# Self-attention weighs the values of four token tiles at once, one in each column group

## The diff under test

Weighing waits until four tiles (a group) have their probabilities placed, in four `own` matrices. Then for each head four matmuls follow one another, one of each tile, each in its own column group. A group is done in four quarters of four heads, each in a PSUM bank of its own in turn, and two quarters stand behind unit 0 and two behind unit 1 of every second block. The last group comes behind the last block. ScalarE moves a quarter out of all 128 partitions at once. The placing of sample blocks 2 and 3 goes from VectorE to GpSimd. The values have four buffers in place of two; the weight pieces lie in the memory of `own[2]` and `own[3]`, which are zeroed once the weights are split. The small `act_spare` activation is gone, and the blocks are unrolled instead of looped.

```diff
+    TOGETHER = 4
+    GROUPS = BLOCKS * T // TOGETHER
+    QUARTERS = H // 4
...
-        own = [mem.sbuf(f"own{i}", [P, H, P]) for i in range(2)]
+        own = [mem.sbuf(f"own{i}", [P, H, P]) for i in range(TOGETHER)]
+
+        piece = [own[2 + j // 2][:, j % 2 * H // 2:(j % 2 + 1) * H // 2, :].rearrange("p h w -> p (h w)")
+                 .rearrange("p (c n) -> p c n", c=MC) for j in range(RING)]
...
-        ps_o = stack.enter_context(nc.psum_tensor("s_ps_o", [P, 2, BANK], F32))
+        ps_o = mem.banks("ps_o", 2)
...
+        def finished_group(n):
+
+            return n // 2 - 1 if n % 2 == 0 and n >= 2 else None
...
-                def weigh(i, k, t, half):
...
-                    for h in range(half * H // 2, (half + 1) * H // 2):
-                        done = pe.matmul(ps_o[quadrant((T * k + t) % 4), h // 4 % 2, h % 4 * P:(h % 4 + 1) * P],
-                                         v_sb[k % 2][:, t, h * D:(h + 1) * D], own[t][:, h, :],
-                                         start=True, stop=True)
+                def weigh(group, quarter):
+                    at = QUARTERS * group + quarter
+                    if quarter == 0:
+                        pe.wait_ge(own_by_act, 2 * TOGETHER * (group + 1))
+                        pe.wait_ge(own_by_pool, 2 * TOGETHER * (group + 1))
+                    if at >= 2:
+                        pe.wait_ge(out_copied, at - 1)
+                    for h in range(4):
+                        head = 4 * quarter + h
+                        for i in range(TOGETHER):
+                            v = v_sb[(T * group + i // T) % 4]
+                            done = pe.matmul(ps_o[quarter % 2][quadrant(i), h * P:(h + 1) * P],
+                                             v[:, i % T, head * D:(head + 1) * D], own[i][:, head, :],
+                                             start=True, stop=True)
                     done.then_inc(out_ready, 1)
...
+                for n in range(BLOCKS):
+                    follows = n + 1 < BLOCKS
+                    group = finished_group(n)
                     if follows:
-                        x_transposes(i, k + 1)
+                        x_transposes(n + 1)
                     for t in range(T):
...
+                        score(n, t)
+                        for u in range(3):
+                            if follows:
+                                unit(n + 1, 3 * t + u)
+                            if group is not None and t == 0 and u < 2:
+                                weigh(group, 2 * u)
+                                weigh(group, 2 * u + 1)
+                for quarter in range(QUARTERS):
+                    weigh(GROUPS - 1, quarter)
...
-                def regroup(i, k, t, half):
...
+                def regroup(group, quarter):
+                    act.wait_ge(out_ready, QUARTERS * group + quarter + 1)
                     act.activation(
...
+                        mixed[:, group, :, :].rearrange("p (b n) q -> p n b q", n=H)[:, 4 * quarter:4 * quarter + 4],
+                        ps_o[quarter % 2][:, :].rearrange("p (n b q) -> p n b q", b=BT, q=Q),
                         ACT.Copy).then_inc(out_copied, 1)
...
+                def place(n, t):
+                    tile = T * n + t
+                    pool.wait_ge(probs_turned, tile + 1)
+                    if tile >= TOGETHER:
+                        pool.wait_ge(out_ready, QUARTERS * (tile // TOGETHER))
+                    for b in (2, 3):
+                        pool.tensor_copy(own[tile % TOGETHER][quadrant(b), :, quadrant(b)],
+                                         probs_t[quadrant(b), :, :]).then_inc(own_by_pool, 1)
+                        pool.wait_ge(own_by_pool, 2 * tile + b - 1)
```

More of the change, by code:

```diff
@@ L1273, in self_attend @@
         mem = Memory(nc, stack, "s")
-        piece = [mem.sbuf(f"piece{i}", [P, MC, PW]) for i in range(RING)]
         w_hl = mem.pair("w", [P, MC, 3 * M])
@@ L1281, in self_attend @@
         qk_t = [mem.sbuf(f"qk_t{i}", [P, 2 * HG, W]) for i in range(2)]
-        v_sb = [mem.sbuf(f"v_sb{i}", [P, T, M]) for i in range(2)]
+        v_sb = [mem.sbuf(f"v_sb{i}", [P, T, M]) for i in range(4)]
         scores = mem.sbuf("scores", [P, H, Q])
@@ L1291, in self_attend @@
         spare = mem.sbuf("spare", [P, 1])
-        act_spare = mem.sbuf("act_spare", [P, 4 * T])
-        own = [mem.sbuf(f"own{i}", [P, H, P]) for i in range(2)]
+        own = [mem.sbuf(f"own{i}", [P, H, P]) for i in range(TOGETHER)]
+        piece = [own[2 + j // 2][:, j % 2 * H // 2:(j % 2 + 1) * H // 2, :].rearrange("p h w -> p (h w)")
+                 .rearrange("p (c n) -> p c n", c=MC) for j in range(RING)]
         ps_m = mem.banks("ps_m", 2)
         ps_s = stack.enter_context(nc.psum_tensor("s_ps_s", [P, 4, BANK], F32))
-        ps_o = stack.enter_context(nc.psum_tensor("s_ps_o", [P, 2, BANK], F32))
+        ps_o = mem.banks("ps_o", 2)
         piece_in = [mem.sem(f"piece_in{i}") for i in range(RING)]
@@ L1323, in self_attend, with kept @@
         own_by_act = mem.sem("own_by_act")
-        own_by_dve = mem.sem("own_by_dve")
+        own_by_pool = mem.sem("own_by_pool")
         out_ready = mem.sem("out_ready")
         out_copied = mem.sem("out_copied")
[L1331 to L1344, removed]
         def quadrant(b):
             return slice(b * Q, (b + 1) * Q)
-        def kept(k, u):
+        def kept(n, u):
             if u < HG:
-                return qk_t[k % 2][:, 2 * u:2 * u + 2, :]
-            return v_sb[k % 2][:, u - HG, :]
+                return qk_t[n % 2][:, 2 * u:2 * u + 2, :]
+            return v_sb[n % 4][:, u - HG, :]
         def in_bank(u):
@@ L1364, in _ @@
                         sp.wait_ge(w_lo, j - RING + 1)
-                    sp.dma_start(piece[j % RING][:, :, :],
+                    sp.dma_start(piece[j % RING],
                                  wqkv_t.rearrange("(c p) n -> p c n", p=P)[:, :, j * PW:(j + 1) * PW]
@@ L1370, in _, with x_transposes @@
             def _(pe):
-                def x_transposes(i, k):
+                def x_transposes(n):
                     for t in range(T):
-                        pe.wait_ge(x_normed, tile(i, k, t) + 1)
-                        if within(i, k - 1):
-                            pe.wait_ge(qkv_by_act if t == 0 else qkv_by_dve, UNITS // 2 * (2 * i + k))
+                        pe.wait_ge(x_normed, T * n + t + 1)
+                        if n >= 1:
+                            pe.wait_ge(qkv_by_act if t == 0 else qkv_by_dve, UNITS // 2 * n)
                         for c in range(MC):
@@ L1379, in x_transposes, with unit @@
                         done.then_inc(xt_ready, 1)
-                def unit(i, k, u):
-                    b = 2 * i + k
-                    if not within(i, k - 1):
+                def unit(n, u):
+                    if n == 0:
                         pe.wait_ge(w_lo, u + 1 if u < PV else PIECES)
                     if u == 0:
-                        pe.wait_ge(xt_lo, T * (b + 1))
+                        pe.wait_ge(xt_lo, T * (n + 1))
                     if u >= 2:
-                        pe.wait_ge(qkv_by_act if u % 2 == 0 else qkv_by_dve, UNITS // 2 * b + u // 2)
+                        pe.wait_ge(qkv_by_act if u % 2 == 0 else qkv_by_dve, UNITS // 2 * n + u // 2)
                     if u < HG:
@@ L1401, in unit, with score @@
                     done.then_inc(qkv_ready, 1)
-                def score(i, k, t):
-                    n = tile(i, k, t)
+                def score(n, t):
                     if t == 0:
[L1406 to L1410, removed]
+                        pe.wait_ge(qkv_by_act, UNITS // 2 * (n + 1))
+                        pe.wait_ge(qkv_by_dve, UNITS // 2 * (n + 1))
+                    if n > 0 or t > 0:
+                        pe.wait_ge(scores_by_act, 2 * (T * n + t))
+                        pe.wait_ge(scores_by_dve, 2 * (T * n + t))
                     for g in range(HG):
@@ L1413, in score @@
                             done = pe.matmul(ps_s[:, h, g * P:(g + 1) * P],
-                                             qk_t[k][quadrant(h), g, t * P:(t + 1) * P],
-                                             qk_t[k][quadrant(h), HG + g, t * P:(t + 1) * P],
+                                             qk_t[n % 2][quadrant(h), g, t * P:(t + 1) * P],
+                                             qk_t[n % 2][quadrant(h), HG + g, t * P:(t + 1) * P],
                                              start=True, stop=True)
@@ L1433, in weigh @@
                     done.then_inc(out_ready, 1)
-                x_transposes(0, 0)
+                x_transposes(0)
                 for u in range(UNITS):
-                    unit(0, 0, u)
-                def stage(i, k):
-                    follows = within(i, k + 1)
+                    unit(0, u)
+                for n in range(BLOCKS):
+                    follows = n + 1 < BLOCKS
+                    group = finished_group(n)
                     if follows:
```

(210 more changed lines are left out.)

## The program it belongs to

```python
def _L0_attn_ref(query, key, value, Wqkv, Wproj, bproj):
    ...
    nh, hn = (NH, HN)            # 16 heads of 32
    ...
    attn = jnp.einsum('gqd,gkd->gqk', q, k) * norm
    attn = jax.nn.softmax(attn, axis=-1)
    ctx = jnp.einsum('gqk,gkd->gqd', attn, v)
    ...
    out = ctx @ Wproj.T + bproj
...
x = x + _L0_attn_ref(_layernorm(x, axis=-1), L0_attn_key, L0_attn_value, L0_attn_Wqkv, L0_attn_Wproj, L0_attn_bproj)
```

## The kernel as it stood

| | before |
|---|---|
| median of 3 runs | 2587.54 us (2587.24 to 2588.82) |
| the profiled execution | 2588.24 us, span 2586.5 us |
| PE busy, matmuls | 2435.8 us (94%), x14003 |
| PE weight loads busy | 2060.7 us (80%) |
| DVE busy | 1599.5 us (62%) |
| ACT busy | 1203.0 us (47%) |
| POOL busy | 1077.3 us (42%) |
| mean granted TensorE clock | 0.969 |

### Its profile

The page is one execution under the profiler, slowest core; times in us unless marked ns, Lnnn a source line. Parts: engine busy times, 40 slices in busy tenths (PEclk is TensorE's granted clock), DMA queues, the critical chain, the costliest instruction groups (busy, mean ns, idle before and its releaser), DMA issues. The chain is left out here.

```text
span 2586.5 us, 43851 instructions
## 1 busy us (share of the span) xinstructions
PE 2435.8 (94%) x14003; PEld 2060.7 (80%) x14003; DVE 1599.5 (62%) x3764; ACT 1203.0 (47%) x2314; POOL 1077.3 (42%) x926
## 2 busy tenths in 40 slices
PE   7999969999999999999999999799998999768997
PEld 5888858888888888888888888688887888557896
DVE  6555546666666666666666666654445565575774
ACT  4333325555555555555555555543332444314664
POOL 3444435555555555555555555300000000023775
PEclk9999989999999999999999999899998999877998
DMA  4343342222222222222222222475541000453665
GB/s 154 115 122 117 110 148 70 77 73 73 84 86 73 73 73 92 79 73 73 82 89 73 73 73 91 124 200 146 137 107 49 1 1 1 159 187 66 114 115 82
DMA packets 211267, 241.74 MB, mean 93 GB/s; under 512 B 10560, under 2 KB 161280, under 8 KB 209920
## 3 DMA queue, kind: packets, MB, share of 16 engines
q1 hardware_dynamic: 200896, 216.73, 26.7%
q0 software_dynamic: 10304, 24.12, 5.4%
HBM read 152.74 MB, written 88.08 MB: 93 GB/s over the span
## 5 line engine op out<-in xcount | busy, mean ns | idle before, releaser
L801 ACT ACTIVATE a_k_sq<-a_ps_keys 128x512 f32<-128x512 f32 x516 | 306.2, 593 | 326.9 <-PE a_ps_keys L23 221.2
L21 PE MATMUL a_ps_keys<-a_wk_hi,a_ctx_t_hi 128*128 128x512 f32 x1024 | 422.6, 413 | 3.8 <-ACT a_k_sq L801 3.8
L23 PE MATMUL a_ps_keys<-a_wk_hi,a_ctx_t_lo 128*128 128x512 f32 x1024 | 405.0, 395 | 0.0
L22 PE MATMUL a_ps_keys<-a_wk_lo,a_ctx_t_hi 128*128 128x512 f32 x1024 | 404.2, 395 | 0.0
L868 DVE TENSOR_REDUCE a_k_ms<-a_k_sq 128x4 f32<-128x512 f32 x512 | 344.1, 682 | 80.2 <-ACT a_k_sq L801 61.0
L1002 POOL TENSOR_TENSOR a_k_rstd<-a_k_var,all_minus_half 128x16 f32<-128x16 f32 x128 | 372.7, 2912 | 14.5 <-PE a_ps_turn L720 4.1
L21 PEld LDWEIGHTS a_ps_keys<-a_wk_hi,a_ctx_t_hi 128*128 128x128 f32 x1024 | 192.9, 188 | 51.0 <-issue 4.1
L23 PEld LDWEIGHTS a_ps_keys<-a_wk_hi,a_ctx_t_lo 128*128 128x128 f32 x1024 | 192.9, 188 | 46.2
L22 PEld LDWEIGHTS a_ps_keys<-a_wk_lo,a_ctx_t_hi 128*128 128x128 f32 x1024 | 193.9, 189 | 37.0
L982 POOL TENSOR_TENSOR a_q_lo<-a_q_in,a_q_hi 128x1024 fp32r<-128x1024 f32 x64 | 160.7, 2511 | 117.5 <-DVE a_q_hi L906 117.5
L998 POOL TENSOR_TENSOR a_k_var<-a_k_ms,all_eps 128x16 f32<-128x16 f32 x128 | 27.5, 215 | 415.0 <-DVE a_k_ms L868 415.0
(11 more groups left out here) (301 smaller groups left out, 6838.4 us busy)
## 6 DMA issues: line engine op xcount, KB each, us to landing
scores_scratch<-q_staged SPq DMA_DIRECT2D x64, 512.0 KB, 4.1
a_q_in<-scores_scratch SPq DMA_DIRECT2D x64, 512.0 KB, 4.1
values_scratch<-kept_x_res SPq DMA_DIRECT2D x64, 512.0 KB, 2.9
ahead_u_in<-values_scratch SPq DMA_DIRECT2D x64, 512.0 KB, 5.2
a_ctx_t_in<-in_ctx_t SPq DMA_DIRECT2D x64, 258.0 KB, 4.2
a_rows_in<-in_ctx_rows SPq DMA_DIRECT2D x64, 256.0 KB
all_raw<-in_experts SPq DMA_DIRECT2D x8, 1473.5 KB, 7.0
q_x_in<-in_x SPq DMA_DIRECT2D x8, 512.0 KB, 5.6
```

The lines of the kernel that those rows point to most:

```text
L21: pe.matmul(out, left_hi, right_hi, start=first, stop=False)
L22: pe.matmul(out, left_hi, right_lo, start=False, stop=False)
L23: return pe.matmul(out, left_lo, right_hi, start=False, stop=last)
L801: act.activation(k_sq[place][:, :], ps_keys[place][:, :], ACT.Square, scale=float(P) ** -0.5).then_inc(keys_squared, 1)
```

## Expected

TensorE was taken to bound the self-attention. Chunks falling from 50.7 to 15 us save 35.7, the last block some 2, unrolling about 1, the end unchanged: 38 us in sum, 2549 us, 8 times in 10 between 2541 and 2566.

## Measured

Faster: a run takes 1.7% less time than it did.

The change made the kernel faster: 2544.07 us median (2543.11 to 2547.63, 4 runs) against 2588.18 us for the kernel before (4 runs), a ratio of 0.9831 with a 95% interval of 0.9814 to 0.9848, or 44.1 us less. The profiled execution took 2543.11 us (span 2541.4 us, mean granted clock 0.969). PE busy is 2383.3 us (before 2435.8), ACT 1173.9 (1203.0), DVE 1589.0 (1599.5), POOL 1100.1 (1077.3), with the same 14003 matmuls.

What follows compares the result with a forecast made beforehand.

Steps and rivals of the forecast that it cites:

- The main cause: In self-attention, bound by TensorE (busy 48.81 of 50 us), regrouping the 512 weighing matmuls shortens the span; chunks save 35.7 us.
- The assumption that column groups overlap as well as row groups: Weighing records priced like score matmuls over four row groups, 0.036 us each: 2.3 us a chunk plus 0.2 for the switch.
- A chunk before: Weighing of 16 records between two projection units: 2.07 us less about 0.12, so 1.95 us; 26 chunks in blocks 0 to 6, 50.7 us.
- Unrolling: Self-attention blocks written out instead of looped: about 1 us saved.
- The extraction and the placing: Extraction of sums becomes 16 moves over all partitions, GpSimd takes over VectorE's placing; both off the path in the loop.
- The last block and the end: Last block some 2 us less, without weighing or extraction between its two tiles; the end about as long as before.
- The end: Four tiles weighed after the last placing instead of one: 128 records need 4.6 us by overlap, 9 by half clock.
- The two chunk prices: In blocks 0 to 6: 1.95 us for each of 26 chunks before, 2.5 us (2.3 and 0.2) for each of 6 after.

## Afterwards

### Why the prediction was right, and where its terms were off

The forecast was 2549 us (2541 to 2566), 38 us less; 2544.07 us were measured, 44.1 us less.

**The main cause held.** I said that TensorE bounds the self-attention and that putting the four tiles of a group into four column groups in turn takes matmul time out. With the tiles grouped and ordered as in the change, but all written to one column group (so that three of four sums are lost), the kernel took 2587.47 us against 2589.65 for the kernel before (ratio 0.9990, 0.9981 to 1.0000); in four groups the ratio is 0.9831. So without the overlap of the column groups some 42 of the 44 us are gone: the overlap is the cause. It shows in a chunk, the weighing between two projection units: its 64 records take 2.10 us, and 7.31 us in one group. The Trainium skill, "TensorE: Matmul & The Clock Gate", section "Measured speedup vs the span model", gives 2.38x for three column tiles. Here the 512 records keep TensorE busy for 59.4 us in one group and 17.7 us in four, 3.4x, and within a chunk four start in the time of one.

**The assumption that column groups overlap as well as row groups was right, but its price was too high.** I took 0.036 us a record from the score matmuls, which rotate over four row groups, by dividing the 1.17 us that 32 records span. That span holds a slow first step (194 ns where later ones are 92) and the length of the last record, 0.27 us. The starts of the score records are otherwise 7, 7, 6 and 92 ns apart, four in 112 ns, so 0.028 us each; the weighing records cost 0.027 us. A chunk costs 2.08 us, not 2.5: 2.5 us over six chunks.

**A chunk before was dearer than I took it.** I counted 1.95 us from the gap between unit matmuls. The first unit matmul behind a chunk also keeps the next one waiting: 0.22 us to its start in place of 0.12, so 2.06 us. Over 26 chunks before that adds 2.9 us. With both put right, 26 x 2.06 - 6 x 2.08 = 41.1 us, and 41.0 were measured between the first scores of block 0 and those of block 7, where 35.7 were forecast.

**Unrolling was put at 1 us and is worth nothing:** the kernel before without its loops took 2588.94 us against 2588.26 (ratio 1.0002), with the stretch at 202.95 us against 202.97.

**The extraction and the placing lie off the path in the loop,** as said. In the kernel before, TensorE's waits for the extraction (8.6 us in all) lie in the last block alone. With the placing of two sample blocks put back from GpSimd on VectorE the stretch stayed at 162.0 us and the total was 2544.85 us.

**The last block and the end were put at 2 us less, and came to 4.9.** Up to the placing of the last tile, 2.1 us are gone (18.2 to 16.1 us), as forecast. The end, from there to the last extraction, I took as unchanged, with 9 us for the last 128 records by pricing all of them at half clock. They took 5.96 us: after 12.2 us in which TensorE stood idle the granted clock was 0.50, the lower of its two levels (1.2 GHz), for the first 4.64 us of them, and then it rose to the upper one. The end fell from 9.5 to 6.7 us because the extraction of a quarter now runs beside the next quarter's matmuls, so that only the last one, 0.6 us, stands alone. Before, each half had to wait for the extraction of the half ahead of it (1.0 us, and 0.2 for the small activation), and three such times stood alone. With all tiles in one group the end took 17.1 us.

**Not foreseen: 1.7 us lost at the start,** 1.5 of them behind the first piece of weights. GpSimd zeroes two of the `own` matrices while VectorE normalises block 1, and two instructions of 0.5 us each took 4.30 us together. With the zeroing put ahead they took 1.00 us, and the first scores came 26.75 us behind the first weight piece in place of 28.6. By the Trainium skill, "SBUF — State Buffer", section "Who interferes with whom", VectorE and GpSimd share a pair of ports, and a `tensor_scalar` of VectorE in a two-port mode and a GpSimd instruction block each other for a whole instruction. The trace agrees in size: 3.3 us more beside 3.55 us of zeroing. No row here names the mode of the instruction or the ports. The zeroing is two instructions of 1.8 us, and the first of VectorE's two waited through both (3.86 us), though its record starts 0.02 us ahead of theirs.

**How near the forecast came is partly luck.** Its terms add up to 38.7 us. The two chunk prices and the last block with its end left out 8.2 us of gain; the loops and the start took 2.7 us of that back. With the 0.9 us that went in the stages behind, that is the 45.1 us between the two profiled spans.

**Why grouping alone gives so little.** In one column group the stretch is 193.25 us against 202.97 before. An interruption of the projection costs 2.06 - 16 x 0.109 = 0.31 us, and 20 fewer give 6.2 us; 32 records more are left to the end, 3.5 us. Those two make the 9.7 us. But the last block with its end then takes 33.1 us (2182.76 to 2215.85) in place of 27.7, and the first scores come 28.44 us behind the first weight piece in place of 27.06, 1.4 us more. That leaves 2.9 us; 2.2 were measured, in an interval from 0 to 4.9.

### What to carry to other kernels

Where the stationary side has 32 columns, put independent matmuls into different column groups and let them follow one another in the instruction order, also if that means holding back results until four are there: here it made 64 records as cheap as 16 (2.08 and 2.06 us). Price such a run by the distances between the starts of records, not by the span of a short run divided by its count. And see what a helper engine does beside VectorE when its work is moved: a filling off the critical path can stretch an instruction on it.

### What the runs showed of the hardware

- Column groups with all 128 rows and fp32 data, each with a moving matrix of its own, ran four at once: starts 7, 7, 6 and 89 ns apart, against 109 ns in one group. At a granted clock of 0.50 (1.2 GHz) 88 of them took 4.64 us, 0.053 us each.
- Overlap doesn't need strict alternation. With four matmuls of one group in turn a record costs 0.064 us (24.33 us over 378 distances), with two groups in turn 0.035 us, with all four in turn 0.027, in one group 0.110. That records of the next group start beside those of the last is read from the start times, which don't name the group.
- GpSimd's zeroing stretched VectorE's normalising from 1.00 to 4.30 us. The same pair of instructions took 4.20 us at the start of the stage already before the change, where the first two matrices are zeroed. In the changed kernel one instruction waited through both fillings (3.86 and 0.53 us); in the kernel with all tiles in one column group each was stretched (2.11 and 2.10 us), for 4.13 us together.
